# Two pixel buffers, half-image squares and a new instruction order in a vision tower on one core

## The diff under test

`xw` becomes two buffers, taken in turn by even and odd images, with a semaphore each for their loads; the load of image n waits for image n - 2 and one more load stands ahead of the loop. `x_side` is laid out with its twelve slices innermost, so that ScalarE writes neighbours together and TensorE reads it with a stride. The square buffer holds half an image; squares and their sums are made by halves, the sums over eight having a function of their own (`sums8`). `pair(b)` of PE, ACT and POOL has the same work in another order, of which the beginnings are shown; `pack_own` and `square` now stand one image further ahead. The arithmetic per image is unchanged.

```diff
@@ -62,6 +62,7 @@
 UNITS = 14
 U_TX, U_QK, U_G, U_SE, U_SPREAD, U_V = 0, 1, 7, 8, 9, 10
 SUM_ROWS = GRID * NBLK // 4
+SQ_STEPS = 8
 XDMAS = 4 * CH
 QDMAS = 2
 TOK_LOADS, LOADS = 8, 15
@@ -143,11 +144,11 @@
         mone = sb("mone", [128, 32])
 
 
-        xw = sb("xw", [128, GRID, IMG])
-        xs_ = sb("x_side", [128, INNER_STEPS, GRID, GRID])
-        xq = sb("xq", [128, GRID * NBLK, HALF])
-
-        w_center = xq[:].rearrange("p a b -> p (a b)")[:, 0:INNER_STEPS * DIM].rearrange("p (a d) -> p a d", a=INNER_STEPS)
+        xw = [sb(f"xw{i}", [128, GRID, IMG]) for i in range(2)]
+        xs_ = sb("x_side", [128, GRID, GRID, INNER_STEPS])
+        xq = sb("xq", [KWIN, GRID * NBLK // 2, HALF])
+
+        w_center = xw[1][:].rearrange("p a b -> p (a b)")[:, 0:INNER_STEPS * DIM].rearrange("p (a d) -> p a d", a=INNER_STEPS)
         q8 = sb("q8", [KWIN, GRID, NBLK])
         q_side = sb("q_side", [KWIN, GRID, GRID])
         q_mid = sb("q_mid", [KWIN, GRID, GRID])
@@ -293,12 +294,12 @@
                     r = c * WIN
                     inner = x[n, c, HALF:IMG - HALF, :].rearrange("(k j) w -> j k w", j=PATCH)
                     for dst, src in (
-                        (xw[r:r + PATCH, 1:GRID, :], inner),
-                        (xw[r + PATCH:r + WIN, 0:GRID - 1, :], inner),
-                        (xw[r + HALF:r + PATCH, 0, :], x[n, c, 0:HALF, :]),
-                        (xw[r + PATCH:r + PATCH + HALF, GRID - 1, :], x[n, c, IMG - HALF:IMG, :]),
+                        (xw[n % 2][r:r + PATCH, 1:GRID, :], inner),
+                        (xw[n % 2][r + PATCH:r + WIN, 0:GRID - 1, :], inner),
+                        (xw[n % 2][r + HALF:r + PATCH, 0, :], x[n, c, 0:HALF, :]),
+                        (xw[n % 2][r + PATCH:r + PATCH + HALF, GRID - 1, :], x[n, c, IMG - HALF:IMG, :]),
                     ):
-                        sp.dma_start(dst, src).then_inc(x_in, 16)
+                        sp.dma_start(dst, src).then_inc(x_in[n % 2], 16)
 
             @existing
             def store(m):
@@ -317,9 +318,12 @@
             @existing
             def reload(n):
 
-                sp.wait_ge(tok_mm, n)
-                sp.wait_ge(squared, n)
-                sp.wait_ge(sides, n)
+                if n < 2:
+                    sp.wait_ge(init_pool, 3)
+                else:
+                    sp.wait_ge(tok_mm, n - 1)
+                    sp.wait_ge(squared, 2 * (n - 1))
+                    sp.wait_ge(sides, n - 1)
                 load(n)
 
             sp.wait_ge(init_pool, 1)
@@ -329,9 +333,10 @@
                              (w_dn[:], wdown), (b_dn[:], bdown), (w_up[:], wup), (e_mask[:], emask)):
                 sp.dma_start(dst, src).then_inc(wload, 16)
             reload(1)
+            reload(2)
             spread_q(0)
             for b in range(B):
-                reload(b + 2)
+                reload(b + 3)
                 spread_q(b + 1)
                 store(b - 1)
             store(B - 1)
@@ -354,9 +359,9 @@
                     pe.wait_ge(sides, n + 1)
                 for i in range(lo, hi):
                     if i < INNER_STEPS:
-                        toks = xw[:, h0:h1, i:IMG:PATCH].rearrange("k a b -> k (a b)")
+                        toks = xw[n % 2][:, h0:h1, i:IMG:PATCH].rearrange("k a b -> k (a b)")
                     else:
-                        toks = xs_[:, i - INNER_STEPS, h0:h1, :].rearrange("k a b -> k (a b)")
+                        toks = xs_[:, h0:h1, :, i - INNER_STEPS].rearrange("k a b -> k (a b)")
                     mm(tok_view[:, ic, 0:DIM + 1], toks, w_tok[:, i, :], start=(i == 0), stop=(i == STEPS - 1))
 
             @existing
@@ -612,107 +617,110 @@
 
             def pair(b):
 
+                up(b - 2)
+                tokens(b + 1, 40, 44)
+                combine(b - 2)
+                turn_probs(b - 1, 8)
                 scores01(b, 3)
-                tokens(b + 1, 40, 44)
-                turn_probs(b - 1, 8)
+                attend(b - 1, 2)
                 tokens(b + 1, 44, 48)
-                attend(b - 1, 2)
-                mean_squares(b + 1)
                 out_proj(b - 1, 0)
                 turn_probs(b, 0)
+                mean_squares(b + 1)
                 scores2(b, 5)
                 out_proj(b - 1, 1)
-                scores01(b, 6)
-                turn_tokens(b + 1)
                 tokens(b + 2, 0, 4)
                 turn_probs(b, 1)
+                scores01(b, 6)
                 tokens(b + 2, 4, 16)
+                turn_tokens(b + 1)
+                tokens(b + 2, 16, 20)
+                turn_probs(b, 2)
+                tokens(b + 2, 20, 24)
                 qk(b + 1, 0)
-                turn_probs(b, 2)
+                scores2(b, 8)
                 qk(b + 1, 1)
-                tokens(b + 2, 16, 20)
+                turn_xf(b - 1)
                 qk(b + 1, 2)
-                tokens(b + 2, 20, 24)
 ...
@@ -763,41 +773,46 @@
         def _(act):
             A = nc.scalar.activation
 
-            own = xw[:].rearrange("k a (w t) -> k a w t", t=PATCH)
+            own = [t[:].rearrange("k a (w t) -> k a w t", t=PATCH) for t in xw]
 
             @existing
             def pack_own(n):
 
-                act.wait_ge(x_in, (n + 1) * 16 * XDMAS)
+                act.wait_ge(x_in[n % 2], (n // 2 + 1) * 16 * XDMAS)
                 for c in range(CH):
-                    last = nc.scalar.copy(own[KWIN:128, :, :, c * QCOL:(c + 1) * QCOL],
-                                          own[c * WIN:(c + 1) * WIN, :, :, INNER_STEPS:PATCH])
+                    last = nc.scalar.copy(own[n % 2][KWIN:128, :, :, c * QCOL:(c + 1) * QCOL],
+                                          own[n % 2][c * WIN:(c + 1) * WIN, :, :, INNER_STEPS:PATCH])
                 last.then_inc(packed, 1)
 
             @existing
             def pack_side(n):
 
+                if not zero(n):
+                    act.wait_ge(tok_mm, n)
                 for c in range(CH):
-                    nc.scalar.copy(xs_[KWIN:128, c * QCOL:(c + 1) * QCOL, :, 0:GRID - 1].rearrange("k t a w -> k a w t"),
-                                   own[c * WIN:(c + 1) * WIN, :, 1:GRID, QCOL:HALF])
+                    nc.scalar.copy(xs_[KWIN:128, :, 0:GRID - 1, c * QCOL:(c + 1) * QCOL],
+                                   own[n % 2][c * WIN:(c + 1) * WIN, :, 1:GRID, QCOL:HALF])
 
             @existing
             def side_left(n):
 
-                act.wait_ge(x_in, (n + 1) * 16 * XDMAS)
-                nc.scalar.copy(xs_[0:KWIN, 0:HALF, :, 1:GRID].rearrange("k t a w -> k a w t"), own[0:KWIN, :, 0:GRID - 1, HALF:PATCH])
+                act.wait_ge(x_in[n % 2], (n // 2 + 1) * 16 * XDMAS)
+                if not zero(n):
+                    act.wait_ge(tok_mm, n)
+                nc.scalar.copy(xs_[0:KWIN, :, 1:GRID, 0:HALF], own[n % 2][0:KWIN, :, 0:GRID - 1, HALF:PATCH])
 
             @existing
             def side_right(n):
 
-                nc.scalar.copy(xs_[0:KWIN, HALF:INNER_STEPS, :, 0:GRID - 1].rearrange("k t a w -> k a w t"), own[0:KWIN, :, 1:GRID, 0:QCOL]).then_inc(sides, 1)
-
-            @existing
-            def square(n):
-                act.wait_ge(x_in, (n + 1) * 16 * XDMAS)
-                if not zero(n):
-                    act.wait_ge(q8_sums, n)
-                A(xq[0:KWIN].rearrange("p a b -> p (a b)"), xw[0:KWIN].rearrange("p a b -> p (a b)"),
+                nc.scalar.copy(xs_[0:KWIN, :, 0:GRID - 1, HALF:INNER_STEPS], own[n % 2][0:KWIN, :, 1:GRID, 0:QCOL]).then_inc(sides, 1)
+
+            @existing
+            def square(n, part):
+                act.wait_ge(x_in[n % 2], (n // 2 + 1) * 16 * XDMAS)
+                if not (zero(n) and part == 0):
+                    act.wait_ge(sq_step, n * SQ_STEPS + 4 * part)
+                h0, h1 = part * (GRID // 2), (part + 1) * (GRID // 2)
+                A(xq[:].rearrange("p a b -> p (a b)"), xw[n % 2][0:KWIN, h0:h1, :].rearrange("p a b -> p (a b)"),
                   ACT.Square).then_inc(squared, 1)
 
             @existing
@@ -897,6 +912,8 @@
             @existing
             def take_av(b, pp):
                 act.wait_ge(av_mm, b * 3 + pp + 1)
+                if pp == 0 and not zero(b):
+                    act.wait_ge(out_mm, b)
                 dst = oT[:, 2 * pp:2 * pp + 2, :]
                 src = AVB[:, 0:2 * TOK].rearrange("p (a b) -> p a b", a=2)
                 if b % 2:
@@ -968,130 +985,132 @@
             def pair(b):
 
                 exps(b - 1, 8)
+                copy_scores(b, 2)
+                take_up(b - 2)
+                take_result(b - 2)
+                copy_probs(b - 1, 8)
                 copy_scores(b, 3)
-                copy_probs(b - 1, 8)
                 exps(b, 0)
                 take_av(b - 1, 2)
+                copy_scores(b, 4)
+                copy_probs(b, 0)
                 take_stats(b + 1)
-                copy_scores(b, 4)
+                side_left(b + 2)
+                pack_side(b + 2)
+                exps(b, 1)
```

(270 more changed lines are left out.)

66 lines of the change are left out of this document (25 added, 41 removed).

## The computation

```python
# 1. tokens: the image and four copies shifted by 8 pixels, 16x16 patches, layer norm, projection
xc = concatenate([x] + shifted copies, axis=1)        # 15 channels
xn = (patches - mu) * rsqrt(var + 1e-5) * gamma + beta
h  = xn @ W.T + b                                     # [64, 196, 192]
# 2. attention on layernorm(h): 12 heads of 64
dots = q @ k.T * scale;  se = dots.mean(over heads);  diagonal = -inf
dots = where(among the top 147 of 196 in its row, dots, -inf) + se
h = h + softmax(dots) @ v @ w_out + b_out
# 3. soft mixture of experts on layernorm(h): 8 experts x 4 slots
logits = l2norm(h_n) @ l2norm(slots) * scale
D = softmax(logits over tokens); C = softmax(logits over slots)
h = h + C @ (gelu((D.T @ X) @ W_down + b_down) @ W_up + b_up)
```

## The kernel as it stood

| what | value |
|---|---|
| time, median of 3 runs | 5185.16 us (5181.37 to 5188.61) |
| the profiled execution | 5183.41 us, span 5181.6 us |
| PE (TensorE) busy | 4400.9 us, 85% |
| DVE (VectorE) busy | 4744.8 us, 92% |
| ACT (ScalarE) busy | 3406.9 us, 66% |
| POOL (GpSimd) busy | 2880.5 us, 56% |
| mean granted TensorE clock | 0.894 |

### One profiled run, no edit

One profiled execution on the slowest core, in us unless ns is written; L12 is line 12 of the kernel. 1 busy time (PEld: TensorE's weight loads), 2 busy tenths in 40 slices (PEclk: granted clock), 3 DMA queues, 4 the chain that ended last, 5 costly groups with the idle time before them and its releaser, 6 DMA issues.

```text
span 5181.6 us, 100532 instructions
## 1 busy us (share of the span) xinstructions
PE 4400.9 (85%) x27908; PEld 3483.7 (67%) x27908; DVE 4744.8 (92%) x23859; ACT 3406.9 (66%) x9197; POOL 2880.5 (56%) x4987
## 2 busy tenths in 40 slices
PE   5788888888898888898888888888988888988885
PEld 4667667667676666676676676676766666766763
DVE  3799999999999999999999999999999999999996
ACT  3666666666666666666666666666676666666663
POOL 3555555555555565556565555555555555565653
PEclk8889898889898899898898998898988898988986
DMA  3110110110111111101101101101101101111100
GB/s 82 19 22 12 21 22 12 22 22 12 22 19 15 22 19 14 22 13 20 22 13 20 22 13 21 22 12 22 22 12 22 22 12 22 15 19 22 16 8 4
DMA packets 164396, 99.41 MB, mean 19 GB/s; under 512 B 62642, under 2 KB 163356, under 8 KB 163612
## 3 DMA queue, kind: packets, MB, share of 16 engines
q1 hardware_dynamic: 163836, 92.98, 14.1%
HBM read 82.51 MB, written 9.63 MB: 18 GB/s over the span
## 4 chain that ended last, share of the span: by engine, by line
PE 52%; ACT 18%; POOL 10%; DMA 9%; SPq 5%; issue 3%; DVE 3%; POOLq 0%; ACTq 0%; DVEq 0%
PE TOKB L360 17%; DMA xw<-in_x 9%; PE PROJ L408 7%; ACT x_side L781 5%; PE PROJ L398 5%; SPq L301 5%; ACT x_side L788 3%; PE PTB L504 3%; ACT xw L773 3%; POOL xq L1174 2%; PE S L463 2%; PE AVB L521 2%; ACT x_side L793 2%; ACT xq L800 2%; DVE sc L1465 2%
## 5 line engine op out<-in xcount | busy, mean ns | idle before, releaser
L1465 DVE MATCH_REPLACE8 sc<-m,sc 128x196 f32<-128x196 f32 x7104 | 2376.3, 338 | 0.0
L1461 DVE MAX8 m<-sc 128x8 f32<-128x196 f32 x7104 | 2160.0, 342 | 82.2 <-ACT xs L867 62.6
L1249 POOL TENSOR_TENSOR rv<-rs,mone 128x2 f32<-128x2 f32 (+1 forms) x608 | 423.1, 696 | 1374.7 <-ACT z L875 1374.6
L360 PE MATMUL TOKB<-w_tok,xw 128*98 128x193 f32 x3072 | 727.9, 395 | 432.2 <-issue 219.4
L360 PEld LDWEIGHTS TOKB<-w_tok,xw 128*98 128x98 f32 x3072 | 636.1, 261 | 504.7 <-issue 261.8
L1241 POOL TENSOR_TENSOR xs<-xs,se 128x392 f32<-128x392 f32 x576 | 607.0, 1056 | 286.2 <-ACT xs L864 180.3
L875 ACT ACTIVATE z<-z,mn 128x196 f32<-128x196 f32 x1184 | 535.1, 458 | 93.2 <-DVE mn L1476 91.3
L398 PE MATMUL PROJ<-xnT,w_qkv 96*128 96x196 f32 x3072 | 581.8, 333 | 3.8 <-ACT xnT L829 3.4
L360 PE MATMUL TOKB<-w_tok,x_side 128*98 128x193 f32 x3072 | 556.0, 326 | 0.0
L1252 POOL TENSOR_SCALAR z<-z,rv 128x196 f32<-128x196 f32 x1184 | 505.3, 439 | 60.8
L398 PEld LDWEIGHTS PROJ<-xnT,w_qkv 96*128 96x128 f32 x3072 | 509.1, 191 | 13.9 <-issue 8.8
(11 more groups left out here) (182 smaller groups left out, 7555.2 us busy)
## 6 DMA issues: line engine op xcount, KB each, us to landing
xw<-in_x SPq DMA_DIRECT2D x384, 182.0 KB
out_tokens<-o SPq DMA_DIRECT2D x64, 147.0 KB
xw<-in_x SPq DMA_DIRECT2D x384, 7.0 KB
w_tok<-in_wcorner SPq DMA_DIRECT2D x1, 2304.0 KB
ql<-qT SPq DMA_DIRECT2D x128, 6.0 KB, 1.9
w_qkv<-in_wqkv SPq DMA_DIRECT2D x1, 1728.0 KB
xq<-in_wcenter SPq DMA_DIRECT2D x1, 1152.0 KB
qT<-in_wqt SPq DMA_DIRECT2D x1, 576.0 KB
```

What stands on the lines that cost most here:

```text
L360: mm(tok_view[:, ic, 0:DIM + 1], toks, w_tok[:, i, :], start=(i == 0), stop=(i == STEPS - 1))
L1249: step(P.tensor_tensor(rv[i][:, 0:cols], rs[i][:, 0:cols], mone[:, 0:cols], ALU.pow), 1)
L1461: V.max(top[:, t, :], sc[i][:, j, :]).then_inc(steps, 1)
L1465: V.match_replace(out=sc[i][:, j, :], in_to_replace=top[:, t, :], in_values=sc[i][:, j, :], imm_value=-BIG).then_inc(steps, 1)
```

## Expected

The prediction took VectorE, nearly full, as the bound: 5185 us less the 307 us wait for logits gives a floor of 4878 us, plus 50 us for remaining late logits or scores, about 4928 us, range 4870 to 5080 us.

## Timing with the edit

Faster: a run takes 5.3% less time than it did.

The kernel after takes 4909.49 us (median of four runs, 4908.33 to 4910.65) against 5183.85 us before, measured beside it. The ratio is 0.947, with a 95% interval of 0.9453 to 0.9486. The forecast was 4928 us, range 4870 to 5080 us.

What follows compares the result with a forecast made beforehand.

Steps and rivals of the forecast that it cites:

- VectorE carries the work; of its idle time one wait of 307 us can go: VectorE idles 437 us; 307 us are one wait, for the logits' small slot reduction; some 130 us are left.
- The standstill ahead of the token product is the load's: TensorE idles 432 us before these products, almost 7 us per image; two buffers take load and packing out of the loop.
- The strided reads cost TensorE little: Strided weight loads of the pixel buffer average 261 ns, below the 326 ns matmul they hide behind, so they cost little.
- Part of the pixel matmuls' length is a lower clock after the standstill and should shrink with it: Pixel matmuls average 395 ns against 326 ns; part of that is a lower clock after TensorE's standstill, shrinking with it.
- 4878 us is VectorE's floor, plus 50 us for late logits: VectorE's floor is 5185 - 307 = 4878 us; 50 us of late logits or scores remain, giving about 4928 us.
- The way to slower, later logits by the new orders: New orders put scores or logits later, about 5 us more per image: about 5215 us; chance of slower 8%.

## Review

### Why the prediction was right, and what it mis-sized

**The cause.** The kernel was paced by a loop through one pixel buffer: token product and the small product of the squares, load, packing, side copies, next token product. VectorE, 92% busy, has only 3% of the chain of waits that ended last; TensorE has 52%, ScalarE 18%, GpSimd 10%, the loads and their issue 14%. The loop made TensorE late with the logits, for which VectorE waited 307 us. The early load into a second buffer and the shorter side copies are the gain. In the old instruction orders the early buffers alone brought the time from 5185 to 4987 us, the new side layout alone to 5083 us, and both to 4865 us. With both in place, making only the load wait for the image before again gave 5083 us. The complete change takes 4909 us.

**VectorE carries the work; of its idle time one wait of 307 us can go: this held.** That wait fell by 262.6 us, and the span by 275.0 us. VectorE now has 62% of the chain.

**The standstill ahead of the token product is the load's: it was so only for the larger part.** The forecast put 12 us per image between product and next pixels, let load and packing leave the loop with the second buffer, and said of the side copies only that they should get shorter. (The 2563.8 us that it took for the end of the token product is the end of the small product of the squares behind it, which the load waits for as well.) With the early load alone TensorE still stood 242.6 us there, 217.8 us of them for the side copies, 199 us of the gain were there, and packing was still on the chain in the old orders (1.9% of it, some 95 us). The layout, which the forecast gave no term, brought 102 us with one buffer and 121 us on top of two.

**The strided reads cost TensorE little: this was wrong in size.** It was inferred from the pixel buffer, whose slices are read with a step of 64 bytes: in the kernel before weight loads of 255 ns (median), matmuls of 334 ns. The side slices are now read with a step of 48 bytes, and their weight loads went from a median of 165 to 309 ns and the matmuls from 327 to 370 ns, 162 us in sum. First the side slices in the kernel after, then both kinds in the kernel before:

```profile
L365 PEld LDWEIGHTS TOKB<-w_tok,x_side x3072: 278/309/310, 59.9 to 4725.3; 128*98 128x98 f32 x192
L365 PE MATMUL TOKB<-w_tok,x_side x3072: 328/370/527, 60.0 to 4725.5; 128*98 128x193 f32 x192
```

```profile
L360 PEld LDWEIGHTS TOKB<-w_tok,xw x3072: 241/255/289, 55.7 to 4986.7; 128*98 128x98 f32 x192
L360 PE MATMUL TOKB<-w_tok,xw x3072: 324/334/647, 55.9 to 4986.9; 128*98 128x193 f32 x192
L360 PEld LDWEIGHTS TOKB<-w_tok,x_side x3072: 162/165/193, 59.7 to 4999.4; 128*98 128x98 f32 x192
L360 PE MATMUL TOKB<-w_tok,x_side x3072: 324/327/329, 59.9 to 4999.6; 128*98 128x193 f32 x192
```

The columns are the least, median and greatest ns. The forecast survived this because shorter copies were worth more than slower matmuls: with the old layout put back in the new orders, TensorE was 147 us less busy and the kernel took 4983 us, 73 us more. The Trainium skill (Advanced Engine Details and Errata, Memory Cachelines) has SBUF lines of 16 bytes and a penalty for reads that change line each time. The trace agrees that both steps are dearer than the contiguous 165 ns. Why 48 bytes, at 309 ns, are dearer than 64 bytes, at 255 ns, stays open.

**Part of the pixel matmuls' length is a lower clock after the standstill and should shrink with it: this held in its first half.** In the kernel before, TensorE stood still from 2507.8 to 2514.2 us and then ran at the lower of its two clock levels (0.50 is 1.2 GHz, 1.00 is 2.4 GHz), with 8 matmuls in 2 us, where it later made 28 in 4 us. The view gives the stretch, its length, the busy us of PE, PEld, DVE, ACT and POOL, and the clock.

```profile
2516.00:2518.00 2.00, 2.00 (x8) 1.79 (x7) 2.00 (x12) 2.00 (x5) 0.70 (x1) 0.50 0.04 8
2520.00:2524.00 4.00, 4.00 (x28) 3.96 (x27) 4.00 (x21) 2.25 (x9) 3.48 (x9) 1.00 0.00 0
```

With the change the mean clock rose from 0.894 to 0.944 and the pixel matmuls fell from 395 to 362 ns on average, 71 us in sum. But that is not the shorter standstill alone. With buffers and layout in the old orders the standstill ahead of the pixel product was the same 103.5 us as after, and yet the matmuls took 386 ns and the mean clock was 0.921. So most of this gain came with the new orders, and it did not make the kernel faster than in the old ones. TensorE's busy time still rose by 21 us, since the side matmuls took 162 us more.

**4878 us is VectorE's floor, plus 50 us for late logits: the number came out about right, partly by luck.** The 50 us stood for logits that come late image after image; such waits measured 16.5 us, and a single wait of 28.1 us, as long as the longest of before, was left beside them, where the floor had taken all 307 us out. Against that VectorE was 16.4 us less busy, for which the forecast had no term. 4878 us is no floor, since the kernel in the old orders took 4865 us: VectorE's busy time, of which the floor is made, moved between 4659 and 4754 us from run to run. The new orders, which the forecast priced only in its way to a slower kernel, cost 44 us against the old. VectorE's books place them: the span is 43.2 us longer, with 12.7 us more waiting for logits, 9.6 us more waiting ahead of the first maxima, and 22.0 us in longer last operations of the chains (489.1 against 467.1 us in sum). Which of the moved lines does it was not tried.

**The way to slower, later logits by the new orders, did not come,** but orders can do it: with packing, squares and sums one image later in the new orders the kernel took 5086 us, 176 us more than after. VectorE's wait for the logits makes up 161.1 us of it (205.7 against 44.6 us). Packing is on the chain that ended last for about 83 us, and TensorE waits 113.8 us for GpSimd's late sums, which it does not do in the kernel after. These two overlap, and no run parts them. So in the new orders the pixel work must run ahead.

### What to carry to other kernels

When the fullest engine waits for a late partner that is itself not full, follow the chain back to the partner's standstill and list everything in the loop: a second buffer takes out the load, but packing and copies ordered behind the same product stay. A microsecond taken out of the loop pays in full only until another limit is met: the early load took about 12 us per image out, 768 us in all, and brought 199 to 218 us. A new order of instructions should be measured apart from the buffers that it came with; here it took back 44 us. The busy time of the fullest engine is no fixed floor: here it moved by up to 94 us between kernels with the same work for it. A strided read should be priced at its own step, not at that of a neighbour.

### What was unexpected of the hardware

VectorE's last operation of a chain, which reads two tensors, takes 339 to 347 ns as a rule (least and median) and up to 1.2 us at times, and these stretches count as busy. In the kernel after its mean is 447 ns, so of the 1184 operations' 489 us some 118 us (an estimate: 100 ns times 1184) are stretch. Two stretches of the timeline of the kernel after, of POOL and of DVE (start, us, engine, line, operation):

```profile
2298.51 1.02 POOL L1265 TENSOR_TENSOR xs<-xs,se 128x392 f32<-128x392 f32 x1
2299.50 2.22 POOL L1198 TENSOR_TENSOR xq<-xq 96x392 f32<-96x392 f32 x2
```

```profile
2298.95 0.80 DVE L1531 CUSTOM_DVE_ANT_0 z<-sc,xs 128x196 f32<-128x196 f32 x1
2299.68 0.08 DVE L1531 DVE_READ_ACCUMULATOR2_ANT mn<- 128x1 f32 x1
2299.68 1.16 DVE L1531 CUSTOM_DVE_ANT_0 z<-sc,xs 128x196 f32<-128x196 f32 x1
```

The first starts at 2298.95 us while GpSimd's addition runs until 2299.53 us, and ends 0.22 us after it; the second starts inside GpSimd's next additions. (GpSimd's times in the profile are rough.) MAX8 and MATCH_REPLACE8, which go through the scores alone, keep their 342 to 343 and 338 ns on average. The Trainium skill (SBUF — State Buffer, SBUF: two separate sides) says that a VectorE operation with two SBUF inputs and a GpSimd operation that reads SBUF exclude each other for the length of an instruction. The trace agrees as far as these places show: the stretched operation ends only after GpSimd's addition. In sum the operation took 501.8 us before, 489.1 us after and 416.6 us with the early buffers alone in the old orders, so VectorE's busy time moves by tens of microseconds. That this comes from where GpSimd's work falls is argued from such places and not shown: no run here moved GpSimd's work alone.
